# Second and third attention: halved layer norms, casts and turned copies on ScalarE

### What is the reference?

```python
x = x + attention_latent(layernorm(x))                 # first attention
h = layernorm(x)
u = h; a = layernorm(u) * g1 + b1                      # second attention: two norms
q, k, v = rope(a @ Wq), rope(a @ Wk), a @ Wv
u = u + softmax(causal(q @ k.T / sqrt(8))) @ v @ Wproj
x = x + u + moe(layernorm(u) * g2 + b2)
h = layernorm(x)                                       # third attention: one norm, no rope
q, k, v = h @ Wq, h @ Wk, h @ Wv
x = x + softmax(causal(q @ k.T / sqrt(8))) @ v @ Wo + bo
x = x + ffn(layernorm(x))
```

### Which lines change?

The norms of the second and third attention and of what follows them are done in two halves of two token tiles each, over more steps. ScalarE makes the two casts of each query and key (`first_cast`, `second_cast`) and copies the turned maxima into the query stacks (`turned`); VectorE keeps the two subtractions (`rest`, `last_piece`). In the third attention the first cast reads the product in its bank, and the copy to `qk` is gone. The steps at which operands are made are later. Cut to its core:

```diff
-SMALL_TURN_STEP, OPERAND_STEP = 6, 8
+SMALL_TURN_STEP, OPERAND_STEP = 9, 11
+CAST_STEP = OPERAND_STEP + 3
-ROTATED = {"q": 0, "qr": 1, "k": 4, "kr": 5}
-PLAIN = {"q": 0, "k": 4}
-SECOND_NORM_STEP, SECOND_TURN_STEP, SECOND_OPERAND_STEP = 11, 17, 20
+ROTATED = {"q": 0, "qr": 1, "k": 5, "kr": 6}
+PLAIN = {"q": 3, "k": 8}
+SECOND_NORM_STEP, SECOND_TURN_STEP, SECOND_OPERAND_STEP = 9, 17, 19
...
 # ScalarE
+            def turned(s, b, name, g):
+                s.work.wait_ready(act, b, name)
+                rows = bank(s, name)[:, :].bitcast(BF16)[SHIFT_ROW:SHIFTED, 0:T].rearrange("p (o t) -> p o t", o=1)
+                nc.scalar.activation(QS[SHIFT_ROW:SHIFTED, GROUP * g:GROUP * g + GROUP, :],
+                                     rows.to_broadcast([SHIFTED - SHIFT_ROW, GROUP, T]), ACT.Copy
+                                     ).then_inc(free(s, name), 1)
+            def first_cast(s, b, w, rope):
+                if rope:
+                    act.wait_ge(s.roped.sem, s.roped.at(b, w + 1))
+                    src = qk
+                else:
...
+                    s.work.wait_ready(act, b, "qk"[w])
+                    src = bank(s, "qk"[w])[:, :]
+                nc.scalar.activation(piece[:, w, 0, :], src, ACT.Copy).then_inc(s.cast.sem, 1)
+            def second_cast(s, b, w, rope):
+                if rope:
+                    act.wait_ge(s.rest.sem, s.rest.at(b, w + 1))
+                else:
+                    s.work.wait_copied(act, b, "qk"[w])
+                nc.scalar.activation(piece[:, w, 1, :], rot[:, 0, :], ACT.Copy).then_inc(s.cast.sem, 1)
...
+                        for w in range(2):
+                            if n == CAST_STEP + 5 * w:
+                                first_cast(loop, b, w, rope)
+                            if n == CAST_STEP + 5 * w + 1:
+                                second_cast(loop, b, w, rope)
...
 # VectorE
                 if n == first:
-                    spread_of(s, b, step, xb)
-                if n == first + NORM_WAIT:
-                    step(normalised(s, b, 0, xb, Ub))
-                    spread_of(s, b, step, Ub)
-                if n == first + 2 * NORM_WAIT:
-                    normalised(s, b, 1, Ub, H).then_inc(s.normed.sem, 1)
+                    sums_of(xb, EARLY)
+                if n == first + 1:
+                    spread_of(s, b, step, xb, LATE)
+                if n == first + 3:
+                    step(normalised(s, b, 0, xb, Ub, EARLY))
+                    sums_of(Ub, EARLY)
+                if n == first + 4:
+                    step(normalised(s, b, 0, xb, Ub, LATE))
+                    spread_of(s, b, step, Ub, LATE)
+                if n == first + 6:
+                    normalised(s, b, 1, Ub, H, EARLY)
+                if n == first + 7:
+                    normalised(s, b, 1, Ub, H, LATE).then_inc(s.normed.sem, 1)
...
+            def rest(s, b, w, src):
+                dve.wait_ge(s.cast.sem, s.cast.at(b, 2 * w + 1))
+                return v.tensor_tensor(rot[:, 0, :], src, piece[:, w, 0, :], ALU.subtract)
+            def last_piece(s, b, w):
+                dve.wait_ge(s.cast.sem, s.cast.at(b, 2 * w + 2))
                 v.tensor_tensor(piece[:, w, 2, :], rot[:, 0, :], piece[:, w, 1, :], ALU.subtract
                                 ).then_inc(s.split.sem, 1)
...
-                        for k in range(3):
-                            if n == OPERAND_STEP + 4 * w + 1 + k:
-                                operand(s, b, step, w, k)
+                        operand(s, b, w, n - OPERAND_STEP - 5 * w)   # last_piece at 5
...
-                        for k in range(2):
-                            if n == OPERAND_STEP + 4 * w + k:
-                                plain(s, b, step, w, k)
+                        plain(s, b, w, n - OPERAND_STEP - 5 * w)     # last_piece at 5
```

More of the change, by code:

```diff
@@ L37 @@
 AHEAD = 15
+EARLY, LATE = range(TILES // 2), range(TILES // 2, TILES)
 CONSTS, TABLES = 2, 6
@@ L246 @@
 FIRST_MAXIMA = [f"max{m}" for m in range(AHEAD)] + ["turn0"]
-ROTATED = {"q": 0, "qr": 1, "k": 4, "kr": 5}
-PLAIN = {"q": 0, "k": 4}
-SECOND_NORM_STEP, SECOND_TURN_STEP, SECOND_OPERAND_STEP = 11, 17, 20
+ROTATED = {"q": 0, "qr": 1, "k": 5, "kr": 6}
+PLAIN = {"q": 3, "k": 8}
+SECOND_NORM_STEP, SECOND_TURN_STEP, SECOND_OPERAND_STEP = 9, 17, 19
+SECOND_CAST_STEP = SECOND_OPERAND_STEP + 3
 def nothing(n):
@@ L268, in first_following @@
     return names + [f"v{k}" for k in EARLY_VALUES if value_step(k) == n]
-LOGITS_STEP, PEAK_STEP, EXP_STEP, FIRST_CHOICE_STEP, SECOND_CHOICE_STEP, COUNT_STEP, KEEP_STEP = 9, 10, 11, 13, 15, 19, 20
-WEIGHT_STEP = 22
+LOGITS_STEP, PEAK_STEP, EXP_STEP, FIRST_CHOICE_STEP, SECOND_CHOICE_STEP, COUNT_STEP, KEEP_STEP = 11, 12, 13, 15, 17, 20, 21
+WEIGHT_STEP = 23
 def before_experts(n):
@@ L493, in __init__ @@
                 self.split, self.spilt, self.done = [tallies.get(k) for k in ("split", "spilt", "done")]
+                self.roped, self.rest, self.cast = [tallies.get(k) for k in ("roped", "rest", "cast")]
                 self.inverse, self.rows = [tallies.get(k) for k in ("inverse", "rows")]
@@ L530, in small_phases @@
                                     dict(probs=ST_BANKS, pv=2 * PV_GROUPS, y=PV_BANKS), steps,
-                                    norms, last_steps, split=(2, 2, 0), spilt=(spills, spills, 0), **stacks)
+                                    norms, last_steps, split=(2, 2, 0), roped=(2, 2, 0), rest=(2, 2, 0),
+                                    cast=(4, 4, 0), spilt=(spills, spills, 0), **stacks)
         highs = HEADS + 2 * TILES + 1
@@ L542, in program @@
                                       high=(highs, highs, 0), latents=(1, 1, 0))
-        B0, B1, B2 = small_phases("b", A2.work, ROTATED, before_experts, 2, 15)
+        B0, B1, B2 = small_phases("b", A2.work, ROTATED, before_experts, 2, 8)
         M0 = Stage.first("m", B2.work, step=(M_STEPS, 0), exp=(1, 0), masks=(1, 0), gate=(1, 0), taken=(1, 0), inputs=(1, 0),
@@ L548, in program @@
                      step=0, exp=0, masks=0, gate=0, taken=0, inputs=0, var=0, rstd=0, normed=0)
-        C0, C1, C2 = small_phases("c", M2.work, PLAIN, before_ffn, 1, 9, 1)
+        C0, C1, C2 = small_phases("c", M2.work, PLAIN, before_ffn, 1, 3, 1)
         F0 = Stage.first("f", C2.work, step=(3, 0))
@@ L724, in attention @@
                     for k in range(norms):
-                        if n == norm_step + k * NORM_WAIT:
+                        if n == norm_step + k * (NORM_WAIT + 1) + 1:
                             inverse_root(following, b, k)
@@ L857, in turn_y, with copied @@
                 last.then_inc(s.work.ready.sem, 1)
-            def copied(s, b, names):
+            def copied(s, b, names, then=None):
                 for k in range(WORK_BANKS):
                     there = [name for name in names if s.work.bank(name) == k]
-                    if there:
+                    if there and (then is None or s.work.bank(then) != k):
                         s.work.wait_copied(pe, b, there[-1])
@@ L927, in small_output @@
                 turn_y(s, b, GROUPS - 1)
-                copied(s, b, [f"y{g}" for g in range(GROUPS)])
+                copied(s, b, [f"y{g}" for g in range(GROUPS)], "yT")
                 s.work.wait_free(pe, b, "yT")
@@ L1296, in small_take_out, with small_attention_of @@
                 nc.scalar.activation(yS[:, g % 2, :], pv[g % PV_BANKS][:, :], ACT.Copy).then_inc(s.y.sem, 1)
-            def small_attention_of(s, b, more):
+            def turned(s, b, name, g):
[9 more added lines that the diff above has]
+                else:
+                    if w == 0 and s.spilt.start > 0:
+                        act.wait_ge(s.spilt.sem, s.spilt.at(b, 0))
+                    s.work.wait_ready(act, b, "qk"[w])
[7 more added lines that the diff above has]
+                nc.scalar.activation(piece[:, w, 1, :], rot[:, 0, :], ACT.Copy).then_inc(s.cast.sem, 1)
+            def small_attention_of(s, b, is_next, more):
                 for n in range(STEPS + 1):
@@ L1301, in small_attention_of @@
                         small_exponential(s, b, n)
+                        g = n // GROUP_TILES + 1
+                        if n % GROUP_TILES == GROUP_TILES - 3:
+                            if g < GROUPS:
+                                turned(s, b, f"turn{g}", g)
+                            elif is_next:
+                                turned(s, b, "next_turn", 0)
                     for g in range(GROUPS):
@@ L1376, in more @@
                             small_hT(loop, b, rope)
-                    small_attention_of(loop, b, more)
+                        for w in range(2):
[3 more added lines that the diff above has]
+                                second_cast(loop, b, w, rope)
+                    small_attention_of(loop, b, True, more)
                     small_values(loop, b)
                     copy(loop, b, "yT", yN)
-                small_attention_of(last, 0, beside)
```

(99 more changed lines are left out.)

### What did one profiled run look like?

How to read it: one execution, slowest core, us unless ns; L and a number is a source line. 1 busy time by engine, 2 the same in 40 slices (tenths; PEclk the granted TensorE clock), 3 DMA queues, 4 the chain that set the end, 5 groups by cost and what they waited for, 6 DMA issues and landing times.

```text
span 1359.7 us, 24469 instructions
## 1 busy us (share of the span) xinstructions
PE 1233.1 (91%) x7856; PEld 818.1 (60%) x7856; DVE 883.2 (65%) x2093; ACT 657.5 (48%) x1132; POOL 364.3 (27%) x525
## 2 busy tenths in 40 slices
PE   6899989999998988788788988999999898989987
PEld 3577767777776866534343444888888544444434
DVE  4768777785777689586868683233333687877733
ACT  3366646665664646134343446544543244444442
POOL 2144424434442645022222222000000022222210
PEclk9799999999999989689898998999999699999999
DMA  4000000000000004512121200000002221313001
GB/s 125 1 1 2 1 0 0 0 0 0 0 0 3 14 12 106 140 51 51 39 61 37 63 1 1 1 1 0 0 0 56 46 67 36 83 29 97 10 1 31
DMA packets 51979, 39.69 MB, mean 29 GB/s; under 512 B 13220, under 2 KB 49488, under 8 KB 51920
## 3 DMA queue, kind: packets, MB, share of 16 engines
q1 hardware_dynamic: 51136, 38.66, 10.9%
q0 software_dynamic: 784, 0.28, 0.2%
HBM read 28.78 MB, written 9.44 MB: 28 GB/s over the span
## 4 chain that ended last, share of the span: by engine, by line
PE 70%; DVE 14%; issue 8%; SPq 2%; DMA 2%; ACT 2%; DVEq 1%; POOL 0%; POOLq 0%; ACTq 0%
PE values L846 9%; PE scores L808 8%; PE values L832 8%; PE values L1107 7%; PE work L772 7%; PE work L780 7%; PE scores L804 5%; DVE MX L1539 3%; PE work L781 3%; PE scores L811 2%; PE work L1119 2%; PE work L1121 2%; PE work L1120 2%; PE work L948 2%; PE scores L809 1%
## 5 line engine op out<-in xcount | busy, mean ns | idle before, releaser
L1539 DVE TENSOR_REDUCE MX<-work 128x1 f32<-128x512 f32 (+2 forms) x576 | 269.3, 504 | 109.3 <-PE work L781 106.0
L1287 ACT ACTIVATE PS<-scores 128x512 f32<-128x512 f32 x320 | 185.6, 599 | 224.8 <-PE scores L804 224.2
L704 POOL TENSOR_TENSOR PL<-full,PH 128x512 fp32r<-128x512 f32 x160 | 207.2, 1295 | 308.9 <-ACT PH L1263 308.3
L715 POOL TENSOR_SCALAR_AFFINE_SELECT PS<-PS 128x256 f32<-128x256 f32 (+1 forms) x320 | 118.4, 374 | 432.5 <-ACT PS L1287 432.0
L846 PE MATMUL values<-PS,VS 128*32 128x512 f32 (+3 forms) x1024 | 182.4, 462 | 1.6 <-POOL PS L715 1.4
L1262 ACT ACTIVATE full<-scores 128x512 f32<-128x512 f32 x160 | 95.6, 597 | 152.8 <-PE scores L811 150.9
L780 PE MATMUL work<-KS,QS 72*128 72x512 bf16 (+3 forms) x512 | 146.2, 327 | 22.3 <-DVE MX L1539 12.2
L781 PE MATMUL work<-maskb,identb 128*128 128x128 bf16 x768 | 162.9, 236 | 0.0
L804 PE MATMUL scores<-QS,KS 108*128 108x512 bf16 (+3 forms) x512 | 129.3, 317 | 6.1 <-ACT VS L1268 4.3
L1850 DVE SCALAR_TENSOR_TENSOR latent<-values,ge,latent 128x128 f32<-128x128 f32 x128 | 36.1, 344 | 132.6 <-PE values L1107 132.6
L1585 DVE RECIPROCAL sums<-sums 128x128 f32<-128x128 f32 x128 | 120.8, 944 | 0.0
(11 more groups left out here) (186 smaller groups left out, 2408.8 us busy)
## 6 DMA issues: line engine op xcount, KB each, us to landing
QS<-q_pieces SPq DMA_DIRECT2D x96, 96.0 KB
KS<-k_pieces SPq DMA_DIRECT2D x96, 96.0 KB
k_pieces<-piece SPq DMA_DIRECT2D x40, 128.0 KB, 2.4
q_pieces<-piece SPq DMA_DIRECT2D x24, 128.0 KB, 2.4
W<-in_w SPq DMA_DIRECT2D x1, 2048.0 KB
out<-X SPq DMA_DIRECT2D x4, 256.0 KB, 2.3
X<-in_x SPq DMA_DIRECT2D x1, 768.0 KB, 7.9
small<-in_w_small SPq DMA_DIRECT2D x1, 640.0 KB, 5.7
```

The costliest lines, as they stand in the source:

```text
L704: nc.gpsimd.tensor_tensor(PL[:, n % P_RING, :], full[:, n % FULL_RING, :], PH[:, n % P_RING, :].bitcast(F32), ALU.subtract).then_inc(s.low ...
L715: nc.gpsimd.affine_select(blocks, blocks, [[0, blocks.shape[1]], [1, P]], ALU.is_ge, nought, base=0, channel_multiplier=-1).then_inc(s.cau ...
L1287: nc.scalar.activation(PS[:, n % PS_RING, :], st[n % ST_BANKS][:, :], ACT.Exp, scale=HD_S ** -0.5).then_inc(s.probs.sem, 1)
L1539: last = v.tensor_reduce(MX[:, g % 2, i, h % GROUP:h % GROUP + 1], src[:, c:c + w], AX_X, ALU.max, negate=True)
```

### How fast was the old version?

| what | value |
|---|---|
| median of three runs | 1361.76 us (1360.93 to 1363.22) |
| the profiled execution | 1362.44 us, its span 1359.7 us |
| busy TensorE, VectorE, ScalarE, GpSimd | 1233.1, 883.2, 657.5, 364.3 us |
| mean granted TensorE clock | 0.954 of full speed |
| second attention, 680 to 720 us: busy TensorE, VectorE, ScalarE, GpSimd | 34.93, 28.62, 17.58, 11.14 us; clock 0.95 |
| second attention, 640 to 680 us | 31.24, 33.50, 13.74, 9.88 us; clock 0.91 |
| third attention, 1120 to 1160 us | 35.41, 30.17, 18.57, 10.13 us; clock 1.00 |
| third attention, 1080 to 1120 us | 37.44, 33.38, 18.89, 11.44 us; clock 0.89 |

### Faster or slower?

The kernel now needs 4.4% more time.

The changed kernel takes 1421.26 us (median of four runs, 1420.11 to 1425.11) where the kernel before, run beside it, takes 1361.35 us: 1.0443 times as long, with a 95% interval of 1.042 to 1.0465. It is 60 us slower; the forecast was 1357 us.

The account below looks back on a forecast made before the run. TensorE was taken as close to the limit in the second and third attention, VectorE second. About 13 us gained from shorter waits against 9 us lost on late keys gave net 4.5 us: 1357 us, between 1343 and 1373.

Parts of the forecast that it names:

- perhaps 1.5 us in each of six batches: 9 us lost: Second and third attention: TensorE's predicted wait at step 25 for the next batch's first stack, 9 us in all.
- The allowance: Four steps from the last key piece at step 21 to TensorE's need at step 25, at most 7 us.
- The two rounds, spill and load: Five key pieces landing in memory, then six loads of the stack: 3 to 4 us each, 6 to 8 us together.
- the strongest way to the other side: The two rounds take 9 us and more, TensorE waits 4 us in six batches; 24 us lost against 13, 1373 us.
- ScalarE had room: Second and third attention: ScalarE, busy 15 to 19 us of 40, can take VectorE's copies and casts.
- The gain: Fewer TensorE waits for VectorE in the second and third attention: 3 + 6 + 4.5, about 13 us.
- a third of its 9.8 us: Second attention: 9.8 us of TensorE waits hang on splitting the maxima, which stays; a third, 3 us, counted as gained.

### Why was the prediction wrong?

**The main cause.** The changed kernel takes 1421.3 us, 60 us more than before, in the main because it makes the last piece of the next batch's keys ready at step 21 instead of step 15 (second attention) or 13 (third), while TensorE needs the first stack of rows loaded from it at step 25. The way through memory (spill and load) takes 10.2 us, so TensorE waits 7.4 to 8.7 us in each of six batches. With that stack loaded ahead of the spill of the new keys, so that it holds the keys of the batch before, and with the start of the second attention repaired as told below, the kernel took 1351.6 us; with the repair of the start alone it took 1407.2 us: the late stack costs 55.6 us. The kernel before, with its keys made later so that their last piece falls to step 21, rose from 1356.8 to 1404.4 us.

**The failed step.** The prediction named this wait, but priced it at "perhaps 1.5 us in each of six batches: 9 us lost". The 55.6 us are about 9 us a batch. The 1.5 us did not follow from its own terms, 6 to 8 us of way in an allowance of at most 7 us, and three terms were off:

- The allowance. Four steps were taken as up to 7 us, from a mean over a stretch with other work in it. A step near there lasts little over 1 us (TensorE's scores of steps 22 to 25 start within 3.4 us), and the piece is made by VectorE's step 21, not TensorE's: TensorE was at step 24 when it was ready, and asked for the stack 2.0 us after.
- The two rounds, spill and load. They were put at 6 to 8 us together and took 10.2 us, since the transfers were issued one after another: 2.5 us until the last of five spills was issued and 2.0 us until the last of the first six loads was, beside 2.4 and 3.1 us for these last ones to land. The Trainium skill, page "DMA: Bandwidth & Descriptors", section "Issuing engines are not separate DMA queues", says that the sequencer's time to start a DMA is usually small beside the DMA itself. Here one start takes 0.6 us beside 2.36 us until landing, about a quarter, but the five in a row take 3.1 us, longer than that landing.
- The clock. It was left out. After 8.3 us of idleness TensorE's granted clock averaged 0.80 for 9.9 us, an estimate of 2 us more; with the wait gone a batch got 10.3 us (second attention) and 9.7 us (third) shorter, more than the waits themselves.

Even "the strongest way to the other side", 4 us a batch and 1373 us, was less than half of it.

**A cost that was not in the sum.** The copy of the first turned maxima moved from VectorE to ScalarE, behind ScalarE's wait for the expert weights at the start of the second attention. The load ended at 570.4 us, TensorE waited 16.2 us, and 10 us of products that had run during the load came after it. With the stack repaired, putting the copy ahead of that wait took the kernel from 1364.1 (one run) to 1351.6 us: 12.5 us. The full diff showed the order of the two lines; the prediction did not read it. A smaller cost stays open: ahead of the first maxima of the third attention TensorE waits 5.5 us for its stack, 1.7 us before, and about 5 us with both repairs.

**What was right, and its size.** ScalarE had room, and VectorE's shorter pieces took away waits: with both losses repaired the kernel is 0.9951 (0.9935 to 0.9968) times the kernel before, 5 us faster by the medians. The gain was put at 13 us. By the traces it lies in the second attention, 64.8 us a batch against 68.5 us. In two of its batches the listed waits of TensorE fell from 20.0 to 15.0 us: 7.4 us for row maxima and 2.6 us for normed rows went, and 3.9 us for rotated and divided rows came. Three batches of 3.7 us are 11 us, more than the 5 us by the medians. The trace of the kernel before belongs to the runs in which it took 1361.35 us and not 1356.82 us, so how much of the 3.7 us is the change's own is not shown.

The third attention shows no gain, 60.25 against 59.8 us. There TensorE's waits for the row maxima (8.8 us) went, but 4.7 us of waits for a bank came in, since the first cast reads the product in its bank and VectorE frees it only after its subtraction, and 2.7 us more ahead of the turning of the maxima. That these cancel was read from the traces, and not tried by itself.

The wait ahead of the turning of the maxima was put down to their splitting, and a third of its 9.8 us was to be gained. It stayed: in two batches of the second attention 6.5 us before and 7.0 us with both repairs. Its row before names the division of the values (L1601) and not the split: its longest wait, 2.7 us, ended at 603.9 us, just behind that division, while the split had ended at 600.6 us.

### What carries over to other kernels?

Before work is moved to later steps, follow its result to the consumer that needs it first, and count from the time at which the producer's engine finishes to the time at which the consumer's engine asks; here TensorE was at step 24 when VectorE ended step 21, which ate three of the four steps. Time a way through memory from a trace, with the issue of each transfer: the trace of the kernel before already had 3.1 us for the five spills and 2.4 us for the first six loads. When an instruction moves to another engine, read what that engine waits for ahead of the new place: here a copy of 1.87 us took over a wait for weights that it did not need, and TensorE stood still 16.2 us for it.

### What did the runs show of the hardware?

A batch loses more than its wait. During the 8.3 us in which TensorE stood still the granted clock averaged 0.62; it stayed at 0.50 (1.2 GHz) for the first 3.9 us of the work after, and was full again from there on. A copy of 12 rows by 2048 bf16 elements takes ScalarE 1.87 us and VectorE 1.23 us. The Trainium skill, page "ScalarE: Activation LUTs", section "What ACT_TABLE_LOAD costs", gives an activation with immediate scale and bias, on a tile of 128 rows, 186 ns and 0.833 ns for each element of a row. At 2048 elements that is an estimate of 1.89 us, and the trace agrees, with 1.87 us for 12 rows.
